# Two-layer cross-attention on one Trainium2 core: the quadratic products of a group are added on GpSimd before TensorE sums them

## The diff under test

POOL gets a step for chunks 1 and 2 of every group: it adds the product of that chunk, in place, to that of chunk 0. PE waits for both additions and sums chunk 0 alone, with 4 matmuls in place of 12. The load of the context is issued right after the last context transpose of the next batch, for the batch after that. ORDER is rearranged: among others `cT.0'` now stands ahead of `pvz0.1`, `quad0.4.1` ahead of `on0.2` and `pvz0.3`, and `v1.1` ahead of `pvz0.4`.

```diff
 ORDER = [
     "st0.0", "v1.0txt", "quad0.0.0", "quad0.0.1", "st0.1", "quad0.0.2", "quad0.1.0", "quad0.1.1", "pvz0.0", "st0.2",
-    "quad0.1.2", "quad0.2.0", "quad0.2.1", "pvz0.1", "st0.3", "on0.1", "quad0.2.2", "quad0.3.0", "pvz0.2", "st0.4",
-    "quad0.3.1", "on0.2", "quad0.3.2", "quad0.4.0", "pvz0.3", "quad0.4.1", "on0.3", "root.0", "quad0.4.2", "cT.0'", "pvz0.4",
-    "on0.4", "root.1", "ipsc", "sem", "v1.1", "kT1.0", "v1.2", "pipT", "ipo", "kT1.1", "attT0", "cT.1'", "out0", "kT1.2",
...
+    "quad0.1.2", "quad0.2.0", "quad0.2.1", "cT.0'", "pvz0.1", "st0.3", "quad0.2.2", "quad0.3.0", "quad0.3.1", "on0.1",
+    "pvz0.2", "st0.4", "quad0.3.2", "quad0.4.0", "quad0.4.1", "on0.2", "pvz0.3", "quad0.4.2", "on0.3", "root.0", "v1.1",
+    "pvz0.4", "ipsc", "on0.4", "root.1", "kT1.0", "cT.1'", "sem", "v1.2", "cT.2'", "v0.0'", "pipT", "ipo", "kT1.1", "attT0",
...
+        zadd_done = Signal(sem("zadd_done"), NG * (NC - 1))
...
+            sp.wait_ge(*banks.full("first", None, "cT.2'"))
+            load_ctx(1)
...
-                    sp.wait_ge(*banks.full_before(b))
-                    load_ctx(i + 1)
-
                     sp.wait_ge(qA_done.sem, qA_done.at(b, 1))
                     sp.wait_ge(x_bias_done.sem, x_bias_done.at(b, 1))
                     load_x(i + 1)
+
+                    if i + 2 < B:
+                        sp.wait_ge(*banks.full(where, b, "cT.2'"))
+                        load_ctx(i + 2)
...
+                if stem == "quad0" and part >= 1:
+
+                    rows = ROWS0[part]
+                    pool.wait_ge(*banks.emptied(where, b, step))
+                    if part >= 2:
+                        pool.wait_ge(zadd_done.sem, zadd_done.at(b, n * (NC - 1) + part - 1))
+                    nc.gpsimd.tensor_tensor(quad[0:rows, n % 2, 0, :], quad[0:rows, n % 2, 0, :], quad[0:rows, n % 2, part, :],
+                                            ALU.add).then_inc(zadd_done.sem, 1)
...
-                    for c in range(NC):
-                        rows = ROWS0[c]
-                        pe.wait_ge(*banks.emptied(where, b, same(f"quad0.{n}.{c}")))
-                        for j in range(HG):
-                            mm = nc.tensor.matmul(heads_out[j * HROWS:(j + 1) * HROWS, :], quad_one[0:rows, :],
-                                                  quad[0:rows, n % 2, c, j * S:(j + 1) * S], start=False, stop=(c == NC - 1))
+                    pe.wait_ge(zadd_done.sem, zadd_done.at(b, (n + 1) * (NC - 1)))
+                    for j in range(HG):
+                        mm = nc.tensor.matmul(heads_out[j * HROWS:(j + 1) * HROWS, :], quad_one[:],
+                                              quad[:, n % 2, 0, j * S:(j + 1) * S], start=False, stop=True)
                     mm.then_inc(heads_full.sem, 1)
```

More of the change, by code:

```diff
@@ L503, in attention @@
                 layer = 0 if stem.endswith("0") else 1
-                if stem == "xT0":
+                if stem == "quad0" and part >= 1:
[5 more added lines that the diff above has]
+                                            ALU.add).then_inc(zadd_done.sem, 1)
+                elif stem == "xT0":
                     pool.wait_ge(x_in.sem, x_in.at(b, 16))
```

## The computation

```python
text_ehs, ip_ehs = ctx[:, :-4], ctx[:, -4:]
probs_t = softmax(einsum('bhsd,bhtd->bhst', q, k_t) * attn_scale)
text_out = einsum('bhst,bhtd->bhsd', probs_t, v_t)
qsem = l2norm(einsum('bhst,bte->bhse', probs_t, text_ehs))   # needs |P X|^2 for each query and head
sem = einsum('bhse,bne->bhsn', qsem, l2norm(ip_ehs))
probs_ip = softmax(attn_scores + 0.5 * sem) * spatial_mask
out = (text_out + einsum('bhsn,bhnd->bhsd', probs_ip, v_ip)) @ W_out + b_out + residual
```

## The kernel as it stood

| what | before |
|---|---|
| time, median of 3 runs (lowest to highest) | 2979.9 us (2976.08 to 2980.81) |
| profiled execution: its own time / span in the trace | 2979.52 us / 2977.7 us |
| TensorE granted clock, mean | 0.987 of full speed |
| PE busy / weight loads (PEld) busy | 2816.6 us (95%) / 2342.1 us (79%) |
| DVE busy | 1924.2 us (65%) |
| ACT busy | 1425.2 us (48%) |
| POOL busy | 226.3 us (8%), 173 instructions |
| PE's share of the chain that ended last | 88%; DVE 5%, ACT 3% |

### Profiler output for the unedited kernel

The page is one execution under the profiler, slowest core; times in us unless marked ns, Lnnn a source line. Parts: engine busy times, 40 slices in busy tenths (PEclk is TensorE's granted clock), DMA queues, the critical chain, the costliest instruction groups (busy, mean ns, idle before and its releaser), DMA issues.

```text
span 2977.7 us, 83101 instructions
## 1 busy us (share of the span) xinstructions
PE 2816.6 (95%) x35288; PEld 2342.1 (79%) x35288; DVE 1924.2 (65%) x4320; ACT 1425.2 (48%) x3570; POOL 226.3 (8%) x173
## 2 busy tenths in 40 slices
PE   4899999999999999999999999999999999999997
PEld 3778888778888778888877788877888887788885
DVE  2266666667666666666666766666666666676664
ACT  2245454454554454545445455445454544545543
POOL 0200000000000000000000000000000000000000
PEclk8999999999999999999999999999999999999997
DMA  7200000000000000000000000000000000000000
GB/s 208 72 14 20 20 20 12 11 18 20 20 20 20 6 18 18 20 20 20 12 11 18 20 20 20 20 6 18 18 20 20 20 13 11 18 20 20 20 8 3
DMA packets 68455, 68.16 MB, mean 23 GB/s; under 512 B 31932, under 2 KB 51100, under 8 KB 68092
## 3 DMA queue, kind: packets, MB, share of 16 engines
q1 hardware_dynamic: 68092, 62.86, 7.2%
HBM read 51.86 MB, written 10.98 MB: 21 GB/s over the span
## 4 chain that ended last, share of the span: by engine, by line
PE 88%; DVE 5%; ACT 3%; DMA 2%; issue 1%; SPq 1%; DVEq 0%; ACTq 0%
PE work L544 51%; PE work L558 9%; PE scores L716 9%; PE heads_out L753 4%; PE heads_out L735 4%; PE scores L703 4%; PE heads_out L741 3%; DVE qB L1075 3%; PE heads_out L757 2%; PE work L767 2%; DMA ip_nat<-in_ctx 2%; ACT V L798 1%; DVE kB L1069 1%; ACT attT L798 1%; DVE part L1126 1%
## 5 line engine op out<-in xcount | busy, mean ns | idle before, releaser
L1075 DVE TENSOR_REDUCE qB<-scores 112x4 fp32r<-112x16 f32 (+3 forms) x800 | 577.2, 773 | 88.8 <-PE scores L703 88.8
L898 ACT ACTIVATE prob<-scores 125x448 f32<-125x448 f32 (+1 forms) x960 | 497.6, 555 | 36.2 <-PE scores L716 34.4
L1092 DVE TENSOR_TENSOR quad<-work,quad 125x448 f32<-125x448 f32 (+1 forms) x480 | 299.9, 625 | 190.6 <-PE work L544 163.4
L544 PE MATMUL work<-prob_hi,Gh 125*125 125x448 f32 (+1 forms) x960 | 373.5, 389 | 0.0
L544 PE MATMUL work<-prob_hi,Gl 125*125 125x448 f32 (+1 forms) x960 | 351.0, 366 | 0.0
L1087 DVE SCALAR_TENSOR_TENSOR quad<-prob,prob_hi 125x448 f32<-125x448 f32 (+1 forms) x480 | 296.3, 617 | 29.1 <-ACT prob L898 27.9
L896 ACT ACTIVATE prob_hi<-scores 125x448 fp32r<-125x448 f32 (+1 forms) x480 | 268.3, 559 | 94.1 <-PE scores L716 94.1
L499 POOL TENSOR_TENSOR t_f<-t_sq,minus_half 112x16 f32<-112x16 f32 x64 | 125.2, 1957 | 2331.2 <-DVE t_sq L1100 2331.2
L716 PE MATMUL scores<-qTA,kA 32*125 32x112 f32 (+1 forms) x3840 | 245.1, 284 | 1.6 <-ACT prob L898 1.6
L798 ACT ACTIVATE khl<-work 125x320 fp32r<-125x320 f32 (+1 forms) x192 | 83.9, 437 | 338.2 <-PE work L544 338.2
L716 PEld LDWEIGHTS scores<-qTA,kA 32*125 32x125 f32 (+1 forms) x3840 | 186.0, 184 | 60.1 <-issue 41.4
(11 more groups left out here) (213 smaller groups left out, 6364.6 us busy)
## 6 DMA issues: line engine op xcount, KB each, us to landing
ctx_nat<-in_ctx SPq DMA_DIRECT2D x32, 750.0 KB
x_nat<-in_x SPq DMA_DIRECT2D x32, 140.0 KB, 8.5
out<-y_out SPq DMA_DIRECT2D x32, 140.0 KB, 2.0
v_bd<-sp_v_dram SPq DMA_DIRECT2D x32, 100.0 KB
khl<-ip_k_dram SPq DMA_DIRECT2D x32, 100.0 KB
ip_k_dram<-ip_k SPq DMA_DIRECT2D x10, 300.0 KB, 3.2
ip_nat<-in_ctx SPq DMA_DIRECT2D x10, 240.0 KB
V<-ip_v_dram SPq DMA_DIRECT2D x32, 50.0 KB
```

Source lines behind the costliest of these rows:

```text
L544: mm = nc.tensor.matmul(dst, lhsT, rhs, start=(n == 0), stop=(n == len(pairs) - 1))
L898: nc.scalar.activation(prob[0:rows, buf, c, :].rearrange("p (h s) -> p h s", h=HG), src, ACT.Exp)\
L1075: last = v.tensor_reduce(qB[:, n * HG:(n + 1) * HG, 1, s:s + 1], scores[0:S, 0:HG, t0:t1], AX_X, ALU.max, negate=True)
L1092: v.tensor_tensor(quad[0:rows, n % 2, part, :], w[0:rows, 0:GW], quad[0:rows, n % 2, part, :], ALU.mult).then_inc(freed_dve, 1)
```

## Forecast, written ahead of the run

The prediction took PE (95% busy) to bound the kernel, with DVE close behind in layer 0's quadratic stretch. 2980 less 58 for shorter sums plus 40 for blocking and waits gave 2962 us, range 2915 to 3025.

## On the chip

Run time went up by 4.9%.

The changed kernel takes 3125.76 us (median of 4 runs, 3118.86 to 3132.48) against 2979.51 us (median of 4 as well): a ratio of 1.0493, 95% interval 1.0481 to 1.0506, or 146 us more. That is 4.6 us in each of 32 batches. The forecast was 2962 us, some 18 us faster, in a range of 2915 to 3025 us.

What follows compares the result with a forecast made beforehand.

Steps and rivals of the forecast that it cites:

- the shorter sums: Each group's sum on PE: 16 of 24 matmul instructions go, worth 0.34 to 0.41 us, 54 to 65 us over 160 groups.
- waits for the additions: PE's sum in layer 0's quadratic stretch: POOL's last addition now stands before it; part of the 40 us loss.
- DVE blocked by POOL: DVE's two-SBUF-tensor operation beside POOL's additions: up to 0.6 us of blocking per addition, part of the 40 us loss.
- The last step: Earlier context load and rest of the order: should move little, since no wait on the context stands in the loop.
- The cost of the additions: Two POOL additions per group: DVE blocking and the PE waits it gives back, put at 40 us in all.
- The addition: One POOL addition of 448 columns: estimated at 1.2 us, from 0.87 us for 320 columns.
- strongest case for a loss: POOL and DVE fully exclude each other; sums late in four groups per batch; near 3018 us; slower had chance 0.36.

## Looking back

### Why the prediction was wrong

The prediction was 2962 us: 58 us saved by the shorter sums, 40 us lost to waits for the additions and to DVE blocked by POOL, and "the earlier context load and the rest of the order should move little, since no wait on the context stands in the loop". The last step failed, and it is the main cause of the result. The rearranged order, with the earlier context load but with PE's sums as before and no addition on POOL, took 3115 us: 138 of the 146 us that the change cost.

- **The order was read for the wrong wait.** The prediction looked for waits on the load of the context, and the loop has none. What counts is which step of PE stands behind which step of DVE. The new list has `sem`, `v1.2`, `cT.2'`, `v0.0'` in a row. Ahead of `v0.0'`, value products of the next batch, PE waits for DVE's part of `cT.2'`, the last transpose of the context; and DVE, which takes its steps in order, does all of `sem` first. PE's weight loads waited 2.9 us there in each batch. In about every second batch TensorE's granted clock fell to half behind that wait, and products started 0.27 us apart in place of 0.15. With only DVE's and ACT's place of `cT.2'` moved, and every instruction of PE in its place, the kernel took 3061 us, 65 less. The wait is the program's own choice: `v0.0'` reads the first chunk's columns only, and a wait for `cT.0'` alone was not tried.
- **More of the order's cost is the same fault at other places.** The new list also puts `qAT1.0`, the transpose of layer 1's queries, directly ahead of `nat1.0`, which reads it: PE's matmuls waited 0.6 us for ACT there in each batch, 20 us in all, against 1 us in the kernel before. With PE's sums, putting the middle of the batch back as before took the time from 3115 to 3069 us, and putting back the steps around `nat1.0` too took it to 3030. These differences are not prices of single steps. The order in between brought waits of its own: 20 us more than before for the result of `sem`, which stayed, and 19 us ahead of layer 1's query projection (`q1`), which the last step took away again.
- **The saving was sized right.** A group's sum needs 8 instructions in place of 24. With the same order, 0.33 us pass on average from its first matmul to the first one behind it, in place of 0.69, and 0.36 us in each of 160 groups are 58 us.
- **The cost of the additions was put too low.** The additions save 58 us, and what is left of it says what they cost. Where two kernels differ in the additions alone, both with DVE's part of `cT.2'` moved ahead, the one with the additions took 3061 us and the one without 3070: they cost 49 us, by estimate. In the order as changed they made the kernel 11 us slower, 3126 against 3115, and so cost 69, by the same estimate. There the granted clock also stood at half for 68 us of the loop, against 41 without additions; why is not shown. So 40 us came near for the one order, in part by luck: it was put down above all to DVE standing still, and what PE waited for was mostly the addition itself.
- **The wait for the additions depends on the order.** In the new order PE's weight loads waited 49 us for them. With the additions and the order of before the kernel took 3249 us: PE waited 248 us for them, 122 of these in the last group of each batch, where the last addition stands behind a power of 2.9 us in POOL's own list. So the new order hides most of what the additions cost, and costs 138 us itself.
- **DVE blocked by POOL exists, and was priced too dear on average.** DVE's operation with two SBUF tensors took 713 ns on average in place of 617, 46 us over 320 additions, or 0.14 us for each; up to 0.6 was expected. It lost 0.6 us about once in a batch (31 cases), 0.22 in 126 other cases and nothing in the rest. A second operation on two SBUF tensors, `s_gip`, which the prediction did not name, lost 30 us more. DVE's operation on a PSUM and an SBUF tensor stayed at 625 ns. The Trainium skill, "SBUF — State Buffer", section "Who interferes with whom", says that a DVE instruction with two SBUF inputs contends with a GpSimd instruction that reads SBUF, and one with a single SBUF input outside the 2-port modes does not; the two means agree.
- **The addition takes longer than estimated**, 1.40 us on average and 1.15 at the least, against 1.2.
- **What stays open:** the last 49 us over the kernel before. The kernel of 3030 us still differed in later sums of the groups, in the places of `v0.2'` and of layer 1's attention steps, and in the earlier context load, and these were not tried apart. Its trace places a part of the time: PE's weight loads wait 33 us for the result of `sem`, against 13 in the kernel before, and in the loop the clock stands at half for 24 us, which in the kernel before it does not. In no loop of these kernels does PE wait for the context load itself.

The prediction's own strongest case for a loss was that the sums come late and PE loses 0.3 us more than it saves in four groups of each batch. In the changed kernel 97 of 160 sums did come late, but by at most 0.6 us, and 138 of the 146 us came with the order. With the order of before they came later, by 1.6 us per group on average, and cost far more than 0.3 us.

### What to carry to other kernels

Where each engine walks one list in order, a changed list is a change of its own: for each moved step, ask what every engine has ahead of the thing that the step needs, and not only whether its data are loaded. A step that fills the time of a chain must not itself wait for an engine that runs that chain. An operation that moves to another engine also takes its place in that engine's list, behind whatever stands there. To tell a moved operation from the reordering that came with it, run each without the other: here the operation alone cost 272 us, the order alone 138, both 146, each with the earlier context load.

### What the runs showed of the hardware

A wait of PE costs more than its length when the clock falls behind it. In one batch of the changed kernel, after 2.7 us without a matmul, the granted clock was 0.50, the lower of its two levels (1.2 of 2.4 GHz), and the twelve products of `v0.0'` came 0.27 us apart at first in place of 0.15. One batch earlier the clock stayed at 1.00 behind a wait of the same length, and the products came 0.15 us apart. In the kernel with the additions in the order of before the mean granted clock was 0.951 against 0.987. The Trainium skill, "TensorE: Matmul & The Clock Gate", section "What's actually happening", says that the throttled clock is the default and activity releases it. The granted clock agrees: it was 0.50 behind the wait and 1.00 again from 1592 us on, with PE at work.

Beside a running addition on POOL, DVE's two kinds of operation differ. All 158 operations on two SBUF tensors (`L1097`) that began during an addition ended 0.48 us or more behind its end. Those on a PSUM and an SBUF tensor took 0.62 to 0.63 us whether or not an addition ran. So DVE lost about what was left of the addition, which is little on average.
